# First gathers released by the fifth list of rows instead of the sixth, and another order of the last two groups

## The diff under test

The wait of the gathers is `max(window_of(g), FIRST_GATHER) + 1` pieces of the list: it becomes five pieces in place of six for groups 0 to 7. After five windows the first eight groups are final. In the last round (group 12) VectorE scales group 11 before it sums the first two parts of group 12, not after, and TensorE multiplies group 11 before it makes the support of group 12, not after. Two products of no use stand ahead of the last group instead of three.

```diff
-FIRST_GATHER = 5
+FIRST_GATHER = 4
...
-WARM = 3
+WARM = 2
+
+AT_ONCE = GROUPS - 2
...
             for g in range(GROUPS):
+                if g > AT_ONCE:
+                    scale(g - 1)
                 sum_part(g, 0)
                 sum_part(g, 1)
                 if g == 0:
                     own_supports()
                     own_base()
-                else:
+                elif g <= AT_ONCE:
                     scale(g - 1)
...
             for g in range(GROUPS - 1):
-                make_support(g + 1)
+                if g < AT_ONCE:
+                    make_support(g + 1)
                 pe.wait_ge(s_ready, g + 1)
                 pe.wait_ge(*t_landed(g))
                 multiply(t_rows(g), support[:, g % 2], range(OT)).then_inc(multiplied, 1)
...
                 if g == EXTRA_AT:
                     extra_groups(pe, extra_group)
+                if g >= AT_ONCE:
+                    make_support(g + 1)
```

## What the kernel has to compute

```python
a_hat = adjacency + jnp.eye(adjacency.shape[0])
dinv = jnp.sum(a_hat, axis=1) ** (-0.5)
a_norm = dinv[:, None] * a_hat * dinv[None, :]
support = x @ W.T + b
x = _layernorm(x + a_norm @ support, axis=-1)
```

## Baseline

| | before |
|---|---|
| time, median of 3 runs | 328.81 us |
| profiled execution, its time | 327.74 us |
| profiled execution, span of its slowest core (core 1) | 326.1 us |
| spans of the 8 cores | 319.9 to 326.1 us |
| busy: PE, DVE, ACT, POOL | 52%, 50%, 40%, 29% |
| chain of waits: DMA into a_ring, DMA into c_ring | 46%, 24% of the span |
| DMA moved | 95.67 MB, 293 GB/s on average |

### Its profile

One profiled execution on the slowest core, in us unless ns is written; L12 is line 12 of the kernel. 1 busy time (PEld: TensorE's weight loads), 2 busy tenths in 40 slices (PEclk: granted clock), 3 DMA queues, 4 the chain that ended last, 5 costly groups with the idle time before them and its releaser, 6 DMA issues.

```text
span 326.1 us, 3232 instructions; the slowest of 8 cores (319.9 to 326.1 us)
## 1 busy us (share of the span) xinstructions
PE 170.5 (52%) x864; PEld 160.9 (49%) x864; DVE 162.8 (50%) x239; ACT 131.2 (40%) x238; POOL 95.9 (29%) x109
## 2 busy tenths in 40 slices
PE   0560668688878997338070826345171723414280
PEld 0560668688878997326070825335170722414260
DVE  6750749596959982466242333423234323333642
ACT  0770557373637811343242332423243333333612
POOL 8930000000000028764515244150615334100012
PEclk9999999999999999999767567595856657555785
DMA  6999999999999609999999999999999999999502
GB/s 180 314 285 295 315 320 324 311 347 334 315 329 302 238 0 258 302 356 319 315 337 321 354 337 328 336 308 358 327 332 335 337 334 335 348 307 366 212 0 64
DMA packets 16919, 95.67 MB, mean 293 GB/s; under 512 B 1848, under 2 KB 4152, under 8 KB 6840
## 3 DMA queue, kind: packets, MB, share of 16 engines
q0 software_dynamic: 9360, 60.67, 55.5%
q1 hardware_dynamic: 7536, 34.74, 33.3%
HBM read 96.40 MB, written 0.52 MB: 297 GB/s over the span
## 4 chain that ended last, share of the span: by engine, by line
DMA 70%; issue 10%; PE 7%; DVE 4%; ACT 3%; POOL 1%; SPq 1%; another core or an unknown queue 1%; POOLq 0%; DVEq 0%; ACTq 0%
DMA a_ring<-rest,row_at 46%; DMA c_ring<-own_t 24%; PE ps_out L700 3%; ACT junk L390 2%; PE ps_idx L648 2%; DVE own_sum L471 1%; PE ps_turn L745 1%; PE ps_sup L712 1%; POOL t_ring L327 1%; ACT a_ring L400 1%; POOL a_ring L338 0%; ACT L390 0%; DVE group_hot L456 0%; DVE base L521 0%
## 5 line engine op out<-in xcount | busy, mean ns | idle before, releaser
L529 DVE TENSOR_REDUCE parts<-a_ring 128x1 f32<-128x960 f32 (+1 forms) x52 | 59.0, 1137 | 105.2 <-DMA a_ring<-rest,row_at 99.2
L400 ACT ACTIVATE a_ring<-a_ring 128x1120 f32<-128x1120 f32 (+1 forms) x52 | 58.4, 1122 | 111.0 <-DMA a_ring<-rest,row_at 111.0
L390 ACT ACTIVATE junk<-c_ring 128x1024 bf16<-128x1024 f32 x56 | 58.7, 1049 | 44.1 <-DMA c_ring<-own_t 44.0
L653 PE MATMUL ps_out<-one,c_ring 128*128 128x1 f32 x224 | 51.1, 351 | 34.1 <-DMA c_ring<-own_t 34.1
L653 PEld LDWEIGHTS ps_out<-one,c_ring 128*128 128x128 f32 x224 | 50.2, 330 | 35.0 <-issue 35.0
L471 DVE TENSOR_TENSOR own_sum<-own_sum,c_ring 128x1536 f32<-128x1536 f32 x28 | 49.1, 1754 | 30.3 <-DMA c_ring<-own_t 29.5
L327 POOL DMA_INDIRECT t_ring<-own_t,row_at x13 | 13.6, 1047 | 169.1 <-DVE row_at L465 100.9
L338 POOL DMA_INDIRECT a_ring<-rest,row_at x52 | 52.5, 1009 | 17.3 <-issue 12.4
L700 PE MATMUL ps_out<-support,t_ring 128*128 128x128 f32 x208 | 43.4, 397 | 0.6 <-DVE support L546 0.6
L700 PEld LDWEIGHTS ps_out<-support,t_ring 128*128 128x128 f32 x208 | 42.5, 310 | 1.3 <-issue 1.3
L708 PE MATMUL ps_turn<-ident,a_ring 128*128 128x128 f32 x13 | 5.1, 390 | 55.2 <-DMA a_ring<-rest,row_at 45.4
(11 more groups left out here) (77 smaller groups left out, 131.3 us busy)
## 6 DMA issues: line engine op xcount, KB each, us to landing
c_ring<-own_t SPq DMA_DIRECT2D x28, 1024.0 KB, 12.0
own_block<-own_cols SPq DMA_DIRECT2D x4, 1024.0 KB, 15.0
a_ring<-rest,row_at POOLq DMA_INDIRECT x52, 36.3
base<-x_own SPq DMA_DIRECT2D x1, 512.0 KB, 16.4
out<-base SPq DMA_DIRECT2D x4, 128.0 KB, 1.9
t_ring<-own_t,row_at POOLq DMA_INDIRECT x13, 30.7
w_t_sb<-w_t SPq DMA_DIRECT2D x1, 64.0 KB, 8.5
bias<-b SPq DMA_DIRECT2D x1, 64.0 KB, 9.8
```

The source lines that it names most:

```text
L390: nc.scalar.activation(junk[:, k % 2], c_tile(k), ACT.Abs, accum_out=col_abs[:, k:k + 1])\
L400: nc.scalar.activation(share, share, ACT.Copy, accum_out=parts[:, g, H + h:H + h + 1])\
L529: nc.vector.tensor_reduce(parts[:, g, h:h + 1], a_part(g, h)[:, START[h]:START[h] + V_COLS[h]], AX_X, ALU.add)\
L653: done = nc.tensor.matmul(ps_own_deg[:, r:r + 1], tile[:, r * P:(r + 1) * P], one[:], start=False, stop=last and r == tiles[-1])
```

## Expected

The DMA engines were taken to bound the kernel from 150 us to the last gather. 328.8 less 10.5 (idle time) and 0.5 (end) gave 317.8 us, stated as 318.0 us, range 316.0 to 321.0 us.

## Measured

The edit saved 3.8% of the run time.

The changed kernel took 316.69 us (median of 4 runs, 316.22 to 316.85) against 329.32 us for the kernel before in the runs beside it (4 runs, 328.41 to 330.12). The ratio is 0.9615, with a 95% interval of 0.9584 to 0.9646: 12.7 us less, between 11.7 and 13.7 us.

What follows compares the result with a forecast made beforehand.

Steps and rivals of the forecast that it cites:

- the lead: Start of the gathers: the first was to go out at about 106 us instead of 119.74 us, 13.7 us earlier.
- the step that the forecast rested on: Between stream and gathers: only the DMA engines' idle time is won, 10 us plus about 0.8 us, taken as 10.5 us.
- The stream's delay: End of the stream: gathers meet its last 1 to 2 MB and delay it by perhaps 3 us, which should be hidden.
- the ring of three groups: Gathers after the stream: three groups, about 14 MB or 44 us, keep the DMA engines in work until about 155 us.
- The crowding-out: Stream's last loads: queued gathers delay the base some 30 us, DMA runs dry about 25 us, 343 us; chance of slower 0.02.
- The end: Last two groups: last product starts 1.2 us earlier, though its support comes about 1 us later; counted as 0.5 us.
- a lower clock: Last product on TensorE: it would take 3.56 instead of 1.95 us, and the gain at the end would be gone.
- the discount to 0.5 us: Last product: its 1.2 us earlier start was counted as only 0.5 us, since a lower clock might cancel it.

## Review

### Why the prediction was right

The change was forecast at 318.0 us, in a range of 316.0 to 321.0 us. The measured time is 316.69 us, or 0.9615 of the kernel before, so the direction and the range held. The gain was 12.7 us instead of 10.8 us.

**The main cause.** The DMA engines stood idle between the end of the stream and the first gather, and the earlier release of the gathers filled that time. Over the 24 us from 106 to 130 us their busy share rose from a median of 0.555 to 0.985 over the eight cores, which is 10.3 us, while each core moved the same bytes (core 1 95.7 MB both times) at nearly the same steady rate (328 and 336 GB/s on core 1 from 150 to 190 us). The earlier wait alone gave a ratio of 0.9641 (0.9604 to 0.9679), nearly the whole of it. Released yet another window of the stream earlier, the first gather left 16 us sooner and the ratio stayed at 0.9623. So it is the idle time that was worth something, and not the lead. This is the step that the forecast rested on: it took 10.5 us from an idle gap of 10.8 us and not the 13.7 us of lead, and it held.

**The stream's delay.** The forecast had the first gathers delay the stream's last loads by perhaps 3 us, hidden behind the ring of three groups. This step failed harmlessly: there was almost no delay to hide. Counted from the fifth list, the stream's last packet came 0.9 us later (8.4 instead of 7.5 us, medians of the cores), and the lists not at all. The sixth and the last list were written 0.8 us earlier on core 1, as was the fifth before them. The base was ready 7.9 us earlier, as its `own_dinv` stands in GpSimd's program behind 15 gather instructions and came at 129.2 instead of 139.4 us. The forecast overlooked that. The sharing is real when more of the stream is still to come. With the gathers one window earlier, the stream's last loads took 15.8 to 22.2 us, and the sum of the degrees came 14.1 us later.

The Trainium skill, page "DMA: Bandwidth & Descriptors", section "Issuing engines are not separate DMA queues", says that transfers started by different engines run on the same 16 DMA engines and interleave with each other. The traces agree: the loads that SyncE had issued took 15.8 to 22.2 us while GpSimd's gathers were out beside them, and the total rate stayed at 315 to 334 GB/s.

**The crowding-out.** The strongest way to the other side was that the gathers push the stream back, the base comes 30 us late, and the ring runs dry, for 343 us. With the earliest release the base came 13.8 us later (149.96 instead of 136.21 us on core 1), and the DMA share was still 1.00 in each window from 112 to 150 us there, and 0.96 or more in every 5 us from 130 to 170 us on all cores. So the later base is real, but neither the change nor a release 16 us earlier still reached the point where it costs time.

**The end.** The forecast said: the last product starts about 1.2 us earlier, its support comes 1 us later, and a lower clock may take it back, so count 0.5 us. In the traces the last product started 1.3 us earlier after the arrival of group 12's first part (8.4 instead of 9.7 us, medians of the cores). The support came 1.5 us later. The clock took almost nothing back in the changed kernel: the last product needed 2.02 us on seven cores and 2.36 us on one, against 1.95 us before. So the discount to 0.5 us was too large, by about 0.8 us. With the change at the end alone and the old wait of the gathers, part of it was lost on one core of eight: TensorE idled for 2.98 us, was granted 0.57 of full speed, and took 3.65 us for the product. By device time the end alone gave 0.9978 (0.9948 to 1.0008), which does not prove a gain. Most of the 1.3 us comes from the idle product that is gone: taking away that one alone moved the last product by 0.9 us. By device time that gave 0.9974 (0.9947 to 1.0002), not apart from 1 either.

**The missing part.** The filled idle time of 10.3 us and 1.3 us at the end make 11.6 us, where the medians of the runs give 12.7 us, with an interval of 11.7 to 13.7 us. The two profiled executions, though, lie only 11.1 us apart (327.74 and 316.68 us), as the profiled one before was faster than each of the four timed beside the changed kernel (328.41 us at best); the mean span of the eight cores fell by 10.9 us, from 322.8 to 311.9 us. So the traces leave nothing to assign between the executions that they show, and the other 1.6 us of the medians stand in no trace. Of the 1.9 us by which the measured gain exceeds the forecast one, 0.8 us are the discount at the end; no cause is claimed for the rest.

### What to carry to other kernels

When two stages are both bound by DMA, look for a zero in the row of the DMA share where they meet. Here it was worth about its own length and no more, and the wait to move is the one that releases the first transfer of the second stage. Once the gap was closed, an earlier release only traded one stage's bytes for the other's. An instruction that stands behind a queue of issues in an engine's program moves with them, so follow what it releases. And idle products that keep TensorE's clock up should end by the time the real one's input is ready: those that ended later were a delay of their own (2.4 us on core 1 before), while a pause of 2.98 us after them went with a granted clock of 0.57 on one core. Check also what a new order makes later: here it brought the last support 1.5 us later.

### What the runs showed of the hardware that was not expected

A gather instruction on GpSimd took longer while VectorE added tiles, an operation with two inputs. On core 1 of the changed kernel the first one took 1.89 us, and those from 123 to 128 us took 0.99 or 1.00 us. On the eight cores together, 174 gather instructions ran while VectorE did nothing, and they took 0.99 to 1.04 us. In the kernel whose gathers were released one more window earlier, one gather took 2.46 us and one took 1.00 us, 5 us apart, with VectorE adding a tile during the first and idle during the second. Timelines of that kernel, GpSimd and then VectorE:

```profile
106.34 2.46 POOL L329 DMA_INDIRECT t_ring<-own_t,row_at  x1 [0.27 <-issue]
...
111.22 1.00 POOL L340 DMA_INDIRECT a_ring<-rest,row_at  x1 [0.27 <-issue]
```

```profile
106.17 1.76 DVE L473 TENSOR_TENSOR own_sum<-own_sum,c_ring 128x1536 f32<-128x1536 f32 x1 [3.51 <-DMA c_ring<-own_t]
...
108.33 1.76 DVE L473 TENSOR_TENSOR own_sum<-own_sum,own_block 128x1536 f32<-128x1536 f32 x1
...
112.57 1.76 DVE L473 TENSOR_TENSOR own_sum<-own_sum,c_ring 128x1536 f32<-128x1536 f32 x1 [2.48 <-DMA c_ring<-own_t]
```

The Trainium skill, page "GPSIMD Engine Reference", section "Specifications", says that GpSimd's SBUF interfaces are shared with VectorE and are contended by instructions with two SBUF inputs. The additions fit that, but not every operation with two inputs had this effect. On core 1 of the changed kernel a gather took 1.00 us beside a comparison of 128x1024 elements with two inputs (VectorE, then GpSimd):

```profile
111.75 1.26 DVE L453 TENSOR_TENSOR own_support<-slot_rank,rank_slot 128x1024 f32<-128x1024 int32 x1
...
111.76 1.00 POOL L340 DMA_INDIRECT a_ring<-rest,row_at  x1 [0.27 <-issue]
```

What makes the difference is open, as no run here isolated it. The longer instructions cost nothing here: the DMA share of the changed kernel was 0.99 from 112 to 122 us, when five of the eight longer ones of core 1 were issued.
